# First expert stage: a new order of TensorE's work and a clear behind each row gather

## The diff under test

TensorE's step becomes turn of step j, up of step j-2 and down of step j-4; ScalarE's and VectorE's follow it. The transposes and the up products get three PSUM banks instead of two, and waits that this order makes needless are gone. The gather for step j now waits until turn j-6 is done. Behind each gather GpSimd clears a tile of 128x32 and waits until that is done. The operations for the choice weights, 55 of them, now go one to a step. The loops are unrolled by three rounds instead of four.

```diff
@@ -1149,14 +1149,17 @@
 
     R = 8
     ROUNDS = SLOTS0 // R
-    UNROLL = 4
-    assert (ROUNDS - 1) % UNROLL == 0
+    UNROLL = 3
+    assert (ROUNDS - 1) % UNROLL == 0 and R * UNROLL % 3 == 0
+    LEAD = 6
     UP = DC * 2 * I0
     W = UP + D
     with ExitStack() as es:
         sb = lambda n, s, d=fp32: k["sb"](f"x0_{n}", s, d, es)
         w = sb("w", [P, R, W])
         idx = sb("idx", [P, R], u32)
+        hold = sb("hold", [P, 32])
+        held, = sems(nc, k, "x0", "held")
         x = sb("x", [P, R, D])
         xt = sb("xt", [P, R, D])
         gate = sb("gate", [P, R, I0])
@@ -1164,8 +1167,8 @@
         y = sb("y", [P, R, D])
         same = sb("same", [P, K0, E0])
         wsum = sb("wsum", [P, NT])
-        pturn = es.enter_context(nc.psum_tensor("x0_pturn", [P, 2, 512], fp32))
-        pup = es.enter_context(nc.psum_tensor("x0_pup", [P, 2, 512], fp32))
+        pturn = es.enter_context(nc.psum_tensor("x0_pturn", [P, 3, 512], fp32))
+        pup = es.enter_context(nc.psum_tensor("x0_pup", [P, 3, 512], fp32))
         pdown = es.enter_context(nc.psum_tensor("x0_pdown", [P, 2, 512], fp32))
         (indexed, gathers, turned, turn_moved, up_done, gated, hid_ready, down_done, down_moved, late_in, weighed) = sems(
             nc, k, "x0", "indexed gathers turned turn_moved up_done gated hid_ready down_done down_moved late_in weighed")
@@ -1176,10 +1179,10 @@
 
             def rounds(eng, body):
 
-                body(True, 0)
+                body(True, 0, 0)
                 with eng.Fori(1, ROUNDS - UNROLL + 1, UNROLL) as n:
                     for u in range(UNROLL):
-                        body(False, n + u)
+                        body(False, n + u, 1 + u)
 
             @block.sync
             def _(sp):
@@ -1210,42 +1213,40 @@
                 def take_ids(n, s):
                     nc.gpsimd.tensor_copy(idx[:, s:s + 1], ids[:, bass.ds(s * ROUNDS + n, 1)]).then_inc(indexed, 1)
 
-                def body(first, n):
+                def body(first, n, _):
                     for s in range(R):
 
                         ahead, at = (n, s + 1) if s + 1 < R else (n + 1, 0)
                         if not first or s + 1 == R:
                             pool.wait_ge(x_in[at], ahead * 16)
                         take_ids(ahead, at)
-                        if not first:
-                            pool.wait_ge(turned, (n - 1) * R + s + 1)
+                        if not first or s >= LEAD:
+                            pool.wait_ge(turned, n * R + s - LEAD + 1)
 
                         pool.wait_ge(indexed, n * R + s + 1)
                         pool.sem_inc(gathers, 1)
                         nc.gpsimd.indirect_dma_start(x[:, s, :], None, x_rows,
                                                      bass.IndirectOffsetOnAxis(ap=idx[:, s:s + 1], axis=0))\
                             .then_inc(x_in[s], 16)
+                        nc.gpsimd.memset(hold[:, :], 0.0).then_inc(held, 1)
+                        pool.wait_ge(held, n * R + s + 1)
                 take_ids(0, 0)
                 rounds(pool, body)
 
             @block.tensor
             def _(pe):
-                def turn(first, n, s):
+                def turn(n, s, bank):
                     pe.wait_ge(x_in[s], (n + 1) * 16)
-                    if not (first and s < 2):
-                        pe.wait_ge(turn_moved, n * R + s - 1)
                     for c in range(DC):
-                        mm = nc.tensor.transpose(pturn[:, s % 2, c * P:(c + 1) * P], x[:, s, c * P:(c + 1) * P], ident)
+                        mm = nc.tensor.transpose(pturn[:, bank, c * P:(c + 1) * P], x[:, s, c * P:(c + 1) * P], ident)
                     mm.then_inc(turned, 1)
 
-                def up(j, s, rnd, early):
+                def up(j, s, rnd, bank):
                     pe.wait_ge(w_in[s], (rnd + 1) * 16)
                     pe.wait_ge(turn_moved, j + 1)
-                    if not early:
-                        pe.wait_ge(hid_ready, j - 1)
                     for m in range(2):
                         for c in range(DC):
-                            mm = nc.tensor.matmul(pup[:, s % 2, m * P:(m + 1) * P],
+                            mm = nc.tensor.matmul(pup[:, bank, m * P:(m + 1) * P],
                                                   w[:, s, (m * DC + c) * I0:(m * DC + c + 1) * I0],
                                                   xt[:, s, c * P:(c + 1) * P], start=(c == 0), stop=(c == DC - 1))
                     mm.then_inc(up_done, 1)
@@ -1257,66 +1258,59 @@
                     nc.tensor.matmul(pdown[:, s % 2, 0:D], hid[:, s, :], w[:, s, UP:W],
                                      start=True, stop=True).then_inc(down_done, 1)
 
-                def body(first, n):
+                def body(first, n, like):
                     for s in range(R):
-                        turn(first, n, s)
-                        if not (first and s < 1):
-                            up(n * R + s - 1, (s - 1) % R, n if s else n - 1, first and s < 3)
+                        j, m = n * R + s, like * R + s
+                        turn(n, s, m % 3)
                         if not (first and s < 2):
-                            down(n * R + s - 2, (s - 2) % R, first)
+                            up(j - 2, (s - 2) % R, n if s >= 2 else n - 1, (m - 2) % 3)
+                        if not (first and s < 4):
+                            down(j - 4, (s - 4) % R, first and s < 6)
 
                 rounds(pe, body)
-                up(SLOTS0 - 1, R - 1, ROUNDS - 1, False)
-                down(SLOTS0 - 2, R - 2, False)
-                down(SLOTS0 - 1, R - 1, False)
+                for j in (SLOTS0 - 2, SLOTS0 - 1):
+                    up(j, j % R, ROUNDS - 1, j % 3)
+                    down(j - 2, (j - 2) % R, False)
+                for j in (SLOTS0 - 2, SLOTS0 - 1):
+                    down(j, j % R, False)
 
             @block.scalar
             def _(act):
-                def move_turned(first, j, s):
+                def move_turned(j, s, bank):
                     act.wait_ge(turned, j + 1)
-                    if not first:
-                        act.wait_ge(up_done, j - R + 1)
-                    nc.scalar.activation(xt[:, s, :], pturn[:, s % 2, 0:D], ACT.Copy).then_inc(turn_moved, 1)
-
-                def silu(early, j, s):
+                    nc.scalar.activation(xt[:, s, :], pturn[:, bank, 0:D], ACT.Copy).then_inc(turn_moved, 1)
+
+                def silu(j, s, bank):
                     act.wait_ge(up_done, j + 1)
-                    if not early:
-                        act.wait_ge(hid_ready, j - R + 1)
-                    nc.scalar.activation(gate[:, s, :], pup[:, s % 2, 0:P], ACT.Silu).then_inc(gated, 1)
+                    nc.scalar.activation(gate[:, s, :], pup[:, bank, 0:P], ACT.Silu).then_inc(gated, 1)
 
                 def store_y(n, s):
                     act.wait_ge(down_moved, n * R + s + 1)
                     act.dma_start(y_rows[bass.ds((s * ROUNDS + n) * P, P), :], y[:, s, :]).then_inc(y_out[s], 16)
 
-                def body(first, n, second=False):
+                def body(first, n, like):
                     for s in range(R):
-                        j = n * R + s
-                        move_turned(first, j, s)
-                        if not (first and s < 1):
-                            silu(first or (second and s == 0), j - 1, (s - 1) % R)
-                        if not (first and s < 3):
-                            store_y(n if s >= 3 else n - 1, (s - 3) % R)
-
-                body(True, 0)
-                body(False, 1, True)
-                for n in range(2, 1 + UNROLL):
-                    body(False, n)
-                with act.Fori(1 + UNROLL, ROUNDS - UNROLL + 1, UNROLL) as n:
-                    for u in range(UNROLL):
-                        body(False, n + u)
-                silu(False, SLOTS0 - 1, R - 1)
-                for j in range(SLOTS0 - 3, SLOTS0):
+                        j, m = n * R + s, like * R + s
+                        move_turned(j, s, m % 3)
+                        if not (first and s < 2):
+                            silu(j - 2, (s - 2) % R, (m - 2) % 3)
+                        if not (first and s < 6):
+                            store_y(n if s >= 6 else n - 1, (s - 6) % R)
+
+                rounds(act, body)
+                for j in (SLOTS0 - 2, SLOTS0 - 1):
+                    silu(j, j % R, j % 3)
+                    store_y(ROUNDS - 1, (j - 4) % R)
+                for j in range(SLOTS0 - 4, SLOTS0):
                     store_y(ROUNDS - 1, j % R)
                 for s in range(R):
                     act.wait_ge(y_out[s], ROUNDS * 16)
 
             @block.vector
             def _(dve):
-                def multiply(early, j, s):
+                def multiply(j, s, bank):
                     dve.wait_ge(gated, j + 1)
-                    if not early:
-                        dve.wait_ge(down_done, j - R + 1)
```

(77 more changed lines are left out.)

## The program it belongs to

```python
topk_idx, topk_w = _route(x, router_w, e_bias)          # 8 of 64 experts for each row
coef = jnp.zeros((T, E)).at[jnp.arange(T)[:, None], topk_idx].add(topk_w)
g = jnp.einsum('th,ehi->tei', x, Wg)                     # H = 256, I = 128
u = jnp.einsum('th,ehi->tei', x, Wu)
h = jax.nn.silu(g) * u * coef[:, :, None]
moe_out = jnp.einsum('tei,eih->th', h, Wd)
```

## Baseline

| | us |
|---|---|
| median of 3 runs | 1201.04 |
| profiled execution, its time | 1200.15 |
| profiled execution, its span | 1198.4 |
| PE busy | 1054.0 (88%) |
| DVE busy | 646.4 (54%) |
| POOL busy | 578.7 (48%) |
| ACT busy | 438.4 (37%) |
| row gathers, first and last start | 396.8 and 702.0 |
| up products, first and last start | 403.8 and 715.3 |

### Its profile

One profiled execution on the slowest core, in us unless ns is written; L12 is line 12 of the kernel. 1 busy time (PEld: TensorE's weight loads), 2 busy tenths in 40 slices (PEclk: granted clock), 3 DMA queues, 4 the chain that ended last, 5 costly groups with the idle time before them and its releaser, 6 DMA issues. The chain is left out here.

```text
span 1198.4 us, 25438 instructions
## 1 busy us (share of the span) xinstructions
PE 1054.0 (88%) x7496; PEld 868.9 (73%) x7496; DVE 646.4 (54%) x1548; ACT 438.4 (37%) x1149; POOL 578.7 (48%) x754
## 2 busy tenths in 40 slices
PE   8699999998884699999999999479998967988996
PEld 6467777777673599999999988145555536877995
DVE  2487777775689876443443432678988541110111
ACT  2255555553245244444444431123322223323331
POOL 0083333331050688877777735777774002333332
PEclk9799999997998899999999998779998977999999
DMA  6100000000100567787898852334463011456342
GB/s 226 39 1 1 0 0 0 0 1 1 62 14 1 204 196 215 207 246 220 225 252 262 235 162 75 101 97 110 128 197 120 18 45 50 141 196 206 91 128 76
DMA packets 81177, 136.37 MB, mean 114 GB/s; under 512 B 19372, under 2 KB 58031, under 8 KB 78672
## 3 DMA queue, kind: packets, MB, share of 16 engines
q0 software_dynamic: 19584, 52.60, 17.5%
q1 hardware_dynamic: 32144, 55.90, 14.0%
q10 hardware_dynamic: 29376, 27.01, 6.5%
HBM read 195.35 MB, written 36.05 MB: 193 GB/s over the span
## 5 line engine op out<-in xcount | busy, mean ns | idle before, releaser
L1225 POOL DMA_INDIRECT x_x<-m_x_rows,x_idx x200 | 196.8, 984 | 60.3 <-issue 45.5
L1248 PE MATMUL x_pup<-x_xt,x_w 128*128 128x128 f32 x1600 | 213.1, 276 | 0.8 <-DMA x_w<-in_experts 0.8
L1248 PEld LDWEIGHTS x_pup<-x_xt,x_w 128*128 128x128 f32 x1600 | 196.1, 193 | 1.2 <-DMA x_w<-in_experts 1.2
L1504 POOL DMA_INDIRECT rl_y<-m_y_rows,rl_idx x136 | 135.8, 998 | 44.4 <-issue 36.7
L1319 DVE TENSOR_TENSOR x_hid<-x_gate,x_pup 128x128 f32<-128x128 f32 x200 | 57.6, 288 | 160.6 <-PE x_pdown L1257 130.1
L427 POOL TENSOR_TENSOR wa_kheads<-wa_kT,cst 128x544 f32<-128x544 f32 x64 | 73.1, 1151 | 134.7 <-PE wa_scores L506 88.8
L1257 PE MATMUL x_pdown<-x_w,x_hid 128*128 128x256 f32 x400 | 119.6, 381 | 0.3 <-DVE x_hid L1319 0.3
L1279 ACT ACTIVATE x_xt<-x_pturn 128x256 f32<-128x256 f32 x200 | 76.8, 384 | 99.7 <-PE x_pturn L1238 93.7
L2245 DVE TENSOR_TENSOR x_y<-x_pdown,late_b 128x256 f32<-128x256 f32 x24 | 10.2, 425 | 174.6 <-PE x_pdown L2189 174.6
L2177 PE MATMUL x_pup<-x_xt,late_w 128*128 128x128 f32 x768 | 92.8, 280 | 13.0 <-DMA late_b<-in_b 10.9
L2177 PEld LDWEIGHTS x_pup<-x_xt,late_w 128*128 128x128 f32 x768 | 91.1, 196 | 17.3 <-issue 16.6
(11 more groups left out here) (281 smaller groups left out, 1889.4 us busy)
## 6 DMA issues: line engine op xcount, KB each, us to landing
x_w<-in_experts SPq DMA_DIRECT2D x200, 384.0 KB
late_w<-in_w SPq DMA_DIRECT2D x52, 1024.0 KB, 13.0
m_y_rows<-x_y ACTq DMA_DIRECT2D x200, 128.0 KB
m_x_rows<-xn SPq DMA_DIRECT2D x34, 128.0 KB, 1.8
x_x<-m_x_rows,x_idx POOLq DMA_INDIRECT x200
late_b<-in_b SPq DMA_DIRECT2D x24, 128.0 KB
patches<-in_patches SPq DMA_DIRECT2D x3, 864.0 KB, 12.0
rl_y<-m_y_rows,rl_idx POOLq DMA_INDIRECT x136, 2.9
```

Source lines behind the costliest of these rows:

```text
L1225: nc.gpsimd.indirect_dma_start(x[:, s, :], None, x_rows, bass.IndirectOffsetOnAxis(ap=idx[:, s:s + 1], axis=0))\
L1248: mm = nc.tensor.matmul(pup[:, s % 2, m * P:(m + 1) * P], w[:, s, (m * DC + c) * I0:(m * DC + c + 1) * I0], xt[:, s, c * P:(c + 1) * P], s ...
L1504: nc.gpsimd.indirect_dma_start(y[:, t % YR, kk, :], None, y_rows, bass.IndirectOffsetOnAxis(ap=idx[:, n:n + 1], axis=0))\
```

## Measured

New time over old: 1.1085, so slower.

The changed kernel takes 1329.32 us (median of 10 runs, 1323.04 to 1334.76), the kernel before 1200.27 us beside it (10 runs). The ratio is 1.1085, with a 95% interval of 1.1056 to 1.1114: 129 us slower, where 17 us were forecast. The profiled execution has a span of 1328.0 us.

A forecast was written before the change was run, and what follows sets the result against it. GpSimd's gathers were to set the pace, over TensorE's 1.55 us a step: 56 x 1.8 + 143 x 1.6 = 330 us, then 3 us landing and 3 us last step, ending 17 us later; 1217 us, range 1203 to 1236.

The forecast's parts named there:

- TensorE has no gaps that a new order could fill: On TensorE from 440 to 700 us: never idle, so two steps per hand-over have almost nothing to give.
- The 3 us forecast as a gain at the start: At the start, where VectorE did twelve table operations before its first product: about 3 us may come back.
- GpSimd, which gathers the rows, has only 0.2 us a step to spare: On GpSimd's gather chain: 1.34 us a step against TensorE's 1.55, so 0.2 us left before it sets the pace.
- The clear itself put at 0.13 us: On GpSimd behind each gather: a 128x32 clear estimated at 0.13 us, from 0.105 and 0.152 us for other sizes.
- The wait behind the clear put at 0.1 to 0.15 us a step: On GpSimd between clear and index copy: the copy cannot follow the gather at once, 0.13 us in the sum.
- GpSimd's operations stretch while VectorE spreads its table work: On GpSimd in the first 56 steps: operations take longer, 1.8 us a step against 1.6 in the others.
- Less time from the last gather to the end of the stage: At the stage's end: after the last gather only 3 us of landing and 3 us of the last step.
- The form of the sum: Over the stage's gathers: 56 steps of 1.8 us plus 143 of 1.6 us, 330 us, then the end.
- The case for no slowdown: On GpSimd: its own wait costs 0.03 us, step 1.50 us, kernel about 1199 us; within 0.5% put at 0.20.

## Afterwards

### Why the prediction was right in direction and far too small

The main cause of the measured outcome: GpSimd waits for the small clear it has just issued, and after that stop both the next index copy and, above all, the next gather start late. The runs show this delay; that it is preparation which otherwise runs behind the previous gather is the reading that fits all of them, and was not seen directly. With the clear and the wait taken out of the changed kernel it took 1197.8 us against 1329.3. With the clear left in and the wait moved to the clear of the step before, it took 1194.7 us. In the trace the idle time between index copy and gather went from 0.16 to 0.71 us, GpSimd's step (index copy, gather, and now the clear) from 1.34 to 2.18 us, and the gathers, now slower than TensorE's 1.55 us a step, set the pace of the stage.

- **TensorE has no gaps that a new order could fill: right.** The changed kernel without clear and wait took 0.9974 of the time before (0.9948 to 1.0001), with TensorE busy for 100.00 us from 500 to 600 us. The 3 us forecast as a gain at the start did not show clearly. In the changed kernel the first up product even starts later, at 405.7 instead of 403.8 us; without clear and wait it starts at 403.5.
- **GpSimd, which gathers the rows, has only 0.2 us a step to spare before it sets the pace in place of TensorE, and the change uses that up: right as a mechanism.** TensorE now waits 102.3 us for gathered rows, against 8.8 us before. That the clear alone would fit was shown too: with its wait one step late the kernel took no longer than before.
- **The clear itself put at 0.13 us: right.** It took 0.143 us.
- **The wait behind the clear put at 0.1 to 0.15 us a step, 0.13 in the sum: this is the step that failed.** The prediction counted the gap between the clear and the copy, which measured 0.17 us. It missed that the gap between copy and gather would grow too, by 0.55 us. That gap was taken as a fixed 0.16 us. It was short while the copy that the gather waited for had been issued one step earlier, so that, by the reading above, the gather was prepared behind the previous one. With no clear at all, and the gather made to wait for the copy just issued, the same gap was 0.80 us and the kernel took 1278.3 us. So the wait cost 0.17 + 0.55 = 0.72 us a step, not 0.13.
- **GpSimd's operations stretch while VectorE spreads its table work (56 steps put at 0.2 us more than the others): this cost almost nothing.** From 440 to 500 us GpSimd did 81 operations, 27 steps of 2.22 us. From 600 to 700 us it did 134, 44.7 steps of 2.24 us, or 2.18 us without one pause of 3.3 us. The copies took a mean 0.22 us in the first stretch and 0.18 in the second, the gathers 1.04 and 0.98. A long copy hardly lengthens the step any more: where one took 0.43 us, the gap behind it was 0.46 us, together the same 0.89 us as the usual 0.18 and 0.71.
- **Less time from the last gather to the end of the stage, as no full ring is left to work off: right in kind.** The last up product started 7.6 us behind the start of the last gather (843.6 and 836.0), against 13.3 us before, so 5.7 us came back. With the last gather 134.0 us later that gives 134.0 - 5.7 = 128.3 us, which is the shift of the last up product (715.3 to 843.6) and, within a microsecond, the 129 us of the result. The form of the sum (a step times the number of steps, plus the end) held, its step did not: from the first to the last gather (395.9 to 836.0) are 440.1 us, or 2.21 us for each of 199 steps, where 1.6 to 1.8 were put in.
- **The case for no slowdown, a wait on GpSimd's own clear at 0.03 us as between VectorE's operations: refuted.** The gap between clear and copy was 0.17 us in the loop (0.06 in the first round, with constant wait values), and the larger cost stood in front of the gather, a kind of instruction that VectorE's chain did not have.

A sign of the cost stood in the trace of the kernel before. The first gather of the stage had nothing prepared ahead of it and followed two index copies just issued. The gap in front of it was 0.79 us; as it is the first of the stage, that row alone does not rule out another cause:

```profile
396.82 1.17 POOL L1225 DMA_INDIRECT x_x<-m_x_rows,x_idx  x1 [0.79 <-POOL x_idx L1211]
```

The two orders were compared with clear and wait in both: 1318.7 us in the old one, where GpSimd may run ahead by eight steps (one run), 1329.3 in the new one with six. So neither the new order nor the limit is needed for the loss. The limit does not look to bind in the changed kernel either: the last turn came 4.0 us, less than two steps, behind the last gather. The profile names a turn as what ended the idle time before 65 of the 200 gathers, but that time is no longer there (44.8 us in all, 0.69 each) than before the 126 where it names the index copy (86.0 us, 0.68 each).

The Trainium skill, "Advanced Engine Details and Errata", section "Sequencer Loop", has further engine instructions read and queued while the sequencer's microcode executes a control instruction. The trace before is in line with such reading ahead: the copy starts where the gather ends, with no gap, and the next gather 0.16 us behind the copy. With a wait for the clear just issued that gap was 0.71 us, and with a wait for the copy just issued 0.80 us.

### What to carry to other kernels

Where an engine waits for an operation that it has just issued, look at what stands behind the wait. Here the wait cost more than the clear and the gap behind it, because a gather came next; between VectorE's operations the same kind of wait had cost 0.03 us. Price it from a gap in front of the same kind of instruction where nothing was prepared ahead (the first gather's 0.79 us), not from the steady gaps of a loop that runs ahead (0.16 us). If the dependency allows it, wait for the operation of the step before, through a ring of tiles; here that made the same clear free.

On an engine that feeds the busiest one, compare its own pace with the other's before anything is added to it. Here 1.34 against 1.55 us left 0.2 us a step. What the step went over 1.55 us, times 200 steps, went into the time: 2.21 - 1.55 is 0.66 us, or about 130 us in all.

### What the runs showed of the hardware that was not expected

After a stop of its stream GpSimd started a gather about 0.80 us later, even where all wait values are constants, but an index copy only 0.06 us later. That is seen in the first round of the changed kernel, whose timeline reads:

```profile
401.13 0.18 POOL L1214 COPY x_idx<-m_ids 128x1 uint32<-128x1 uint32 x1
401.86 0.98 POOL L1228 DMA_INDIRECT x_x<-m_x_rows,x_idx  x1 [0.55 <-issue]
402.84 0.14 POOL L1231 MEMSET x_hold<- 128x32 f32 x1
403.04 0.18 POOL L1214 COPY x_idx<-m_ids 128x1 uint32<-128x1 uint32 x1
403.78 0.98 POOL L1228 DMA_INDIRECT x_x<-m_x_rows,x_idx  x1 [0.55 <-issue]
```

The clear ends at 402.98 us, the copy starts at 403.04 and the gather at 403.78. The gap of 0.55 us is thus only what the copy leaves uncovered. With no clear and a wait for the copy itself, all 0.80 us stood as the gap between copy and gather. As the copy starts after 0.06 us, most of the 0.80 us belongs to the gather and not to noticing that the clear is done. That it runs beside the copy is seen where a copy is long:

```profile
454.04 0.43 POOL L1214 COPY x_idx<-m_ids 128x1 uint32 x1 [0.17 <-POOL x_hold L1231]
454.94 0.98 POOL L1228 DMA_INDIRECT x_x<-m_x_rows,x_idx  x1 [0.46 <-PE x_pturn L1241]
```

In the loop, where wait values and columns are worked out in registers, the gap between copy and gather is mostly 0.65 to 0.72 us, and the gap between clear and copy grows from 0.06 to 0.17 us. One register operation of the index copy shows in the records with a median 46 ns. What fills the 0.80 us was not measured.
